# Graph attention on one core: who makes the fp16 high parts, and who makes the comparisons, in the first block

## The chip, the cores and the metric

One core of a Trainium2 chip runs the whole kernel. The metric is the device time of one execution in microseconds (us). The kernel before takes 1581.45 us (median of three runs, 1579.29 to 1581.86).

## The reference

The input `x` is 8192 x 128, `adj` is 8192 x 8192 with ones and zeros. There are 4 heads of 32 columns.

```python
h = relu(layernorm(x)); h = (h @ W).reshape(n, 4, 32)
src = einsum('nhd,d->nh', h, a[:32]); dst = einsum('nhd,d->nh', h, a[32:])
e = leaky_relu(src[:, :, None] + dst.T[None], 0.2)      # n x heads x n
attn = softmax(where(adj > 0, e, -9e15), axis=-1)
out = einsum('nhm,mhd->nhd', attn, h).reshape(n, 128)
return x + layernorm(out) * gamma + beta
```

## The kernel before

The exponential of a leaky ReLU is a product of a row factor and a column factor on either side of zero. So the kernel needs no n x n exponential. For each pair of row i and column j it needs the edge (0 or 1) and, for each head, whether src + dst is below zero. Two weighted copies of `h` (one for each side, `expU` and `expV`) are then summed by matrix products with these 0/1 or signed matrices as weights.

The rows are cut into 8 blocks of 1024, the columns into 64 tiles of 128. The main loop runs over 512 steps t, 64 tiles for each of the 8 blocks. In each step:

- Every second step VectorE turns adjacency that a DMA has loaded into fp8 edges (L635), and a transposing DMA on SyncE's queue lays them out as `edge_cols`.
- `signs(t)` compares: for each of 4 heads one 128x1024 result into `below`. `dve_signs(t)` lists the heads that VectorE does (L788); ScalarE does the rest with a steep sigmoid (L958). `below` has four buffers (`DEEP`), so ScalarE waits for the mask of step t-4 before step t.
- `masks(t)` on VectorE (L802) combines `below` and the edges into `maskB`, which has three buffers.
- `products(t)` on TensorE multiplies them with the weights of tile t in eight passes, one for each PSUM bank, that is for each 128 rows: one product with `edge_cols` (L1106), three with `maskB` (L1109) and two halves (L1112, L1114).

The weights of a tile are fp16 in two parts, high and low, and stay for all blocks. They are made during the first block, in groups g of four tiles, two groups ahead of their use. `scale(g)` on VectorE (L760) multiplies in fp32 into the two buffers `xl`, once for each side; `high(g)` on ScalarE (L942) copies each 128x528 buffer to fp16; `low(g)` on VectorE (L767) subtracts that from the fp32. In the loop `scale` stands at t % 4 == 0, before `signs(t + 1)` and `masks(t)`; `high` at t % 4 == 2 in ScalarE's loop; `low` behind `masks(t)` at t % 4 == 3, and it waits for `hi_made`. The next `scale` waits for `lo_made`. Groups 0 and 1 are made ahead of the loop from other buffers. So t = 0 to 55 carry groups 2 to 15.

The order on each engine is the order in which the code is written; the engines meet only through semaphores. GpSimd (L579 to L585) makes three small bf16 parts of a sum ahead of its loop (`mean_made`, which VectorE waits for at t = 2), and has then nothing to do in the first block; later it makes two small operations for each half block (L592, L594). At the end of a block ScalarE copies the eight banks (L971, `copy_sums`, at t % 64 == 3 of the next block), and TensorE waits for each copy before it starts that bank anew.

Of the kernel before, what the change touches and what calls it, by code (L numbers as in the profile page):

```python
# [9 lines left out]
def bass_gat_preln_kernel(nc, x, adj, W, a, gamma, beta, out):  # L10
# [82 lines left out]
    with ctx:  # L93
# [256 lines left out]

        def dve_signs(t):

            return [0] if t % 2 == 0 or t % 8 == 7 or t < NT and t % 16 == 5 else [0, 1]

        def act_signs(t):

# [147 lines left out]
        @block.gpsimd  # L504
        def _(pool):
            def chain():
                return chain_on(pool, pool_step)

            nc.gpsimd.memset(Asd, 0.0).then_inc(asd_clear, 1)
            nc.gpsimd.memset(mhalf, -0.5)  # L510
            nc.gpsimd.memset(epsc, EPS)
            nc.gpsimd.memset(ident[:, :], 0.0).then_inc(pool_step, 1)
            pool.wait_ge(pool_step, 1)
            nc.gpsimd.affine_select(out=ident[:, :], in_=ident[:, :], compare_op=ALU.not_equal, fill=1.0,
                                    base=0, pattern=[[-1, P]], channel_multiplier=1).then_inc(pool_step, 1)
            pool.wait_ge(pool_step, 2)
            pool.sem_clear(pool_step)
            nc.gpsimd.memset(tiny[:, :], 0.0).then_inc(consts_made, 1)
            nc.gpsimd.memset(mean_rows[:, :, :], 0.0).then_inc(tiny_made, 1)
            pool.wait_ge(consts_made, 1)  # L520
            for r in range(3):
                pool.wait_ge(tiny_made, r + 1)
                nc.gpsimd.memset(tiny[32 * r:32 * r + 1, :], TINY).then_inc(tiny_made, 1)
            pool.wait_ge(tiny_made, 4)
            nc.gpsimd.memset(ones[:, :], 1.0)
            nc.gpsimd.memset(haug[:, :, :, HD:HA], 1.0).then_inc(ones_made, 1)

            pool.wait_ge(ones_made, 1)

            def rstd_of(g):  # L530

                ts = slice(g * SG, (g + 1) * SG)
                pool.wait_ge(moments_made, g + 1)
                nc.gpsimd.tensor_scalar(nmr[:, ts], mv[:, ts, 0], -1.0, None, ALU.mult).then_inc(pool_step, 1)
                nc.gpsimd.tensor_tensor(vpe[:, ts], mv[:, ts, 1], epsc, ALU.add).then_inc(pool_step, 1)
                pool.wait_ge(pool_step, 2)
                nc.gpsimd.tensor_tensor(rstd[:, ts], vpe[:, ts], mhalf, ALU.pow).then_inc(pool_step, 1)
                pool.wait_ge(pool_step, 3)
                pool.sem_clear(pool_step)
                nc.gpsimd.tensor_tensor(nmr[:, ts], nmr[:, ts], rstd[:, ts], ALU.mult).then_inc(norm_made, 1)  # L540

            def sum_tiles(st):

                pool.wait_ge(h_copied, st + 1)
                now = haug[:, st * PG:(st + 1) * PG]
                if st > 1:
                    pool.wait_ge(tiles_summed, st - 1)
                nc.gpsimd.tensor_tensor(tile_sums, haug[:, 0:PG] if st == 1 else tile_sums, now, ALU.add).then_inc(tiles_summed, 1)

            for g in range(SSTEPS):  # L550
                rstd_of(g)
                if g >= 5:
                    sum_tiles(g - 4)
            for st in range(SSTEPS - 4, PSTEPS - 1):
                sum_tiles(st)
            pool.wait_ge(col_max, 3)
            nc.gpsimd.partition_all_reduce(small[:, 16:16 + 2 * H + 1], small[:, 0:2 * H + 1], P, RMAX).then_inc(all_max, 1)

            pool.wait_ge(consts_loaded, 32)
            pool.sem_inc(acc_read, 2)  # L560
            og_v = out.rearrange("(b i p) f -> b p i f", i=GIB, p=P)

            def finish(b, half, buf):

                pool.wait_ge(feat_moments, b + 2)
                step = chain()
                last = layernorm_rows(nc.gpsimd, step, buf, half, lambda: step(rstd_rows(step, buf)()))
                pool.sem_clear(pool_step)
                last().then_inc(acc_read, 1)
                pool.wait_ge(acc_read, b + 3)  # L570
                pool.dma_start(og_v[b], buf["yout"]).then_inc(y_stored, 16)

                pool.wait_ge(y_stored, b * 16 + 16)

            takes = fast(pool)
            with pool.If(takes > 0):
                pool.wait_ge(hsum_copied, 1)
                step = chain()
                step(nc.gpsimd.tensor_copy(mean_rows[0:32].rearrange("p h c -> p (h c)"), hsum[0:32]))  # L579
                step(nc.gpsimd.tensor_copy(part16, hsum[:, :]))  # L580
                step(nc.gpsimd.tensor_tensor(split[:, 0], hsum[:, :], part16, ALU.subtract))
                step(nc.gpsimd.tensor_copy(mean_rows[32:64].rearrange("p h c -> p (h c)"), split[32:64, 0]))
                step(nc.gpsimd.tensor_copy(part16, split[:, 0]))
                step(nc.gpsimd.tensor_tensor(split[:, 1], split[:, 0], part16, ALU.subtract))
                nc.gpsimd.tensor_copy(mean_rows[64:96].rearrange("p h c -> p (h c)"), split[64:96, 1]).then_inc(mean_made, 1)  # L585
                pool.sem_clear(pool_step)

                for b in range(BLOCKS):
                    for q in range(2):
                        buf = rows_last if b == BLOCKS - 1 and q == 1 else rows_buf  # L590
                        pool.wait_ge(rows_step[q], b * 9 + 7)
                        nc.gpsimd.tensor_tensor(buf["var"], buf["mv"][:, :, 1], epsc[:, 0:HB], ALU.add).then_inc(var_made, 1)  # L592
                        pool.wait_ge(var_made, b * 2 + q + 1)
                        nc.gpsimd.tensor_tensor(buf["rstd"], buf["var"], mhalf[:, 0:HB], ALU.pow).then_inc(rows_step[q], 1)  # L594
            with pool.Else():
                with pool.Fori(0, GBLOCKS) as b:

                    pool.wait_ge(x_res_loaded, b * 16 + 16)
                    finish(b, 0, ln_gen)
# [290 lines left out]
        def _(act):  # L890
# [46 lines left out]
            with act.If(takes > 0):  # L937
                def high(g, bufs):

                    for k in range(2):  # L940
                        act.wait_ge(scaled, 2 * g + k + 1)
                        nc.scalar.activation(weights[:, g * WG:(g + 1) * WG, k], bufs[k], ACT.Copy).then_inc(hi_made, 1)  # L942

                nc.scalar.activation(small[:, 46:47], epsc[:, 0:1], ACT.Sigmoid)
                for g in range(FIRST_G):
                    high(g, xw[2 * g:2 * g + 2])

                def signs(t):

                    b, k = divmod(t, NT)  # L950
                    if t == 0:
                        act.wait_ge(first_copied, 2 * H)
                    elif k == 0:
                        act.wait_ge(rows_loaded[b % 2], 32 * H * ((b + 1) // 2))
                    if t >= DEEP:
                        act.wait_ge(masks_made, t - DEEP + 1)
                    for h in act_signs(t):
                        last = nc.scalar.activation(below[:, t % DEEP, h], s_rows[b % 2][:, h], ACT.Sigmoid,  # L958
                                                    bias=steep[:, k:k + 1, h], scale=-STEEP, saturate=False)
                    last.then_inc(below_made, 1)  # L960

                def copy_sums(b):

                    if b > 0:
                        act.wait_ge(y_made_half, 2 * b)
                    for it in range(IB):
                        if it < IB - 1:
                            act.wait_ge(tile_done, b * (IB - 1) + it + 1)
                        else:
                            act.wait_ge(masks_used, (b + 1) * NT)  # L970
                        nc.scalar.activation(sums[:, it], acc_f[it], ACT.Copy).then_inc(acc_copied, 1)  # L971

                act.wait_ge(steep_made, 1)
                act.wait_ge(coefs_made, 1)
                for t in range(STEPS):
                    signs(t)
                    g = t // WG + FIRST_G
                    if g < WSTEPS and t % WG == 2:
                        high(g, xl)
                    if t >= NT and t % NT == FLUSH_K:  # L980
                        copy_sums(t // NT - 1)
                copy_sums(BLOCKS - 1)
# [167 lines left out]
```

## Time and profile before

| | us |
|---|---|
| median of three runs | 1581.45 |
| profiled execution | 1582.56 |
| its span, first to last instruction | 1580.8 |
| TensorE busy in the span | 1527.6 (97%) |
| VectorE busy | 1532.2 (97%) |
| ScalarE busy | 1502.5 (95%) |
| GpSimd busy | 107.1 (7%) |

Busy time is the time in which an engine's instructions ran. Matrix products are pipelined and their ends are modelled, so a busy TensorE is not one at its peak. A row of a timeline gives the start, the time from the first start to the last end of the instructions merged in it, the engine, the line, and how many there are. Instructions of one engine overlap a little: the next starts some 0.1 us before the one ahead has ended, so what one costs in a row of many is the distance of the starts. In brackets stands how long the engine sat idle before it and what released it.

### The profile page before, as it was taken

What the parts mean: (1) busy time and instruction counts of PE and PEld (TensorE: products, weight loads), DVE (VectorE), ACT (ScalarE), POOL (GpSimd) and SP (SyncE); (2) the same over time, 40 slices, a digit from 0 to 9 for tenths busy, and PEclk for the clock granted to TensorE, in tenths of its full rate; (3) what the DMA queues carried; (4) which work ended last, traced back from release to release, by engine and by line L of the source; (5) the groups of instructions that cost most, each with busy time, mean ns of one, the idle gap of its engine ahead of it and who ended that gap; (6) DMA issues with size and microseconds to landing.
All of it is one profiled execution on the core that took longest, in us unless ns stands there. A gap on an engine that the chain in (4) does not pass through costs nothing.

```text
span 1580.8 us, 55709 instructions
## 1 busy us (share of the span) xinstructions
PE 1527.6 (97%) x25067; PEld 1457.3 (92%) x25067; DVE 1532.2 (97%) x2049; ACT 1502.5 (95%) x1556; POOL 107.1 (7%) x94
## 2 busy tenths in 40 slices
PE   7788889999999999999999999999999999999996
PEld 7688888999999999999999999999999999999996
DVE  6799999999999999999999999999999999999997
ACT  5799999999999999999999999999999999999994
POOL 5310000010100101000000101001010101001010
PEclk7989999999999999999999999999999999999998
DMA  6578899999899999999998899899999989998861
GB/s 192 150 183 236 188 254 220 235 262 246 242 243 271 229 262 243 240 240 259 265 250 244 240 253 243 251 255 250 245 243 266 252 228 256 260 232 229 240 153 36
DMA packets 374705, 366.92 MB, mean 232 GB/s; under 512 B 276288, under 2 KB 301760, under 8 KB 374464
## 3 DMA queue, kind: packets, MB, share of 16 engines
q1 hardware_dynamic: 373424, 362.80, 87.1%
q8 instruction: 198, 3.24, 0.9%
q10 hardware_dynamic: 1040, 0.52, 0.1%
q14 instruction: 43, 0.35, 0.1%
HBM read 291.70 MB, written 4.46 MB: 187 GB/s over the span
## 4 chain that ended last, share of the span: by engine, by line
PE 83%; DVE 1%; ACT 0%; issue 0%; DVEq 0%; ACTq 0%
PE psum L1109 42%; PE psum L1106 26%; PE psum L1114 7%; PE psum L1112 7%; PE psum L1103 0%; DVE hbig L827 0%; ACT hbig L971 0%; DVE x_res L851 0%; DVE hbig L832 0%; DVE hbig L830 0%; DVE below L846 0%; DVE feat L846 0%; DVE hbig L840 0%; DVE below L840 0%; DVE feat L837 0%
## 5 line engine op out<-in xcount | busy, mean ns | idle before, releaser
L1109 PE MATMUL psum<-weights,maskB 128*128 128x132 f16 x12288 | 1404.1, 223 | 0.0
L1106 PE MATMUL psum<-weights,edge_cols 128*128 128x264 f16 x4096 | 1139.0, 278 | 28.1 <-DVE maskB L802 28.1
L1109 PEld LDWEIGHTS psum<-weights,maskB 128*128 128x128 fp8e4 x12288 | 1052.6, 98 | 66.5
L1114 PE MATMUL psum<-weights,maskB 128*128 128x66 f16 x4096 | 802.4, 196 | 0.0
L1112 PE MATMUL psum<-weights,maskB 128*128 128x66 f16 x4096 | 794.3, 194 | 0.0
L958 ACT ACTIVATE below<-s_first,steep 128x1024 fp8e4<-128x1024 f32 x676 | 708.8, 1143 | 12.9 <-DVE maskB L802 11.6
L958 ACT ACTIVATE below<-hbig,steep 128x1024 fp8e4<-128x1024 f32 x672 | 703.5, 1147 | 12.6 <-DVE maskB L802 11.4
L802 DVE TENSOR_TENSOR maskB<-below,edge_cols 128x2048 uint16<-128x2048 uint16 x512 | 627.5, 1226 | 16.1 <-PE psum L1114 10.8
L1106 PEld LDWEIGHTS psum<-weights,edge_cols 128*128 128x128 fp8e4 x4096 | 401.7, 98 | 29.7 <-issue 29.3
L1114 PEld LDWEIGHTS psum<-weights,maskB 128*128 128x128 fp8e4 x4096 | 400.3, 98 | 0.2 <-issue 0.2
L1112 PEld LDWEIGHTS psum<-weights,maskB 128*128 128x128 fp8e4 x4096 | 395.3, 97 | 0.0
L635 DVE TENSOR_SCALAR region<-region 128x2048 uint8<-128x2048 f32 x256 | 317.1, 1239 | 0.1
L788 DVE TENSOR_SCALAR below<-hbig,negd 128x1024 uint8<-128x1024 f32 x352 | 255.9, 752 | 0.0
L788 DVE TENSOR_SCALAR below<-s_first,negd 128x1024 uint8<-128x1024 f32 x348 | 253.4, 752 | 0.0
L592 POOL TENSOR_TENSOR hbig<-hbig,epsc 128x4 f32<-128x4 f32 x15 | 25.5, 1701 | 1418.3 <-DVE hbig L843 1418.3
L971 ACT ACTIVATE hbig<-psum 128x495 f32<-128x495 f32 x64 | 30.8, 576 | 10.5 <-PE psum L1114 10.5
L594 POOL TENSOR_TENSOR hbig<-hbig,mhalf 128x4 f32<-128x4 f32 x15 | 39.7, 2645 | 1.2
L1032 PE MATMUL psum<-below 128*128 128x128 f32 x128 | 32.0, 343 | 2.7 <-ACT sd L907 2.7
L898 ACT ACTIVATE weights<-weights,below 128x128 f32<-128x128 f32 x64 | 25.4, 488 | 8.4 <-POOL below L540 8.4
L905 ACT ACTIVATE hbig<-psum 128x512 f32<-128x512 f32 x16 | 8.7, 595 | 18.8 <-PE psum L1033 18.8
L1032 PEld LDWEIGHTS psum<-below 128*128 128x128 f32 x128 | 22.1, 216 | 4.0 <-issue 4.0
L1033 PEld LDWEIGHTS psum<-below 128*128 128x128 f32 x128 | 22.0, 216 | 0.0
(105 smaller groups left out, 380.6 us busy)
## 6 DMA issues: line engine op xcount, KB each, us to landing
region<-in_adj_dram SPq DMA_DIRECT2D x256, 1024.0 KB, 8.7
hbig<-sd_scratch SPq DMA_DIRECT2D x32, 256.0 KB, 7.1
s_first<-sd_scratch SPq DMA_DIRECT2D x24, 256.0 KB, 7.8
edge_cols<-region SPq DMA_TRANSPOSE x256, 5.0
x_res<-in_x_dram SPq DMA_DIRECT2D x8, 512.0 KB, 10.5
out_dram<-x_res SPq DMA_DIRECT2D x16, 256.0 KB, 7.9
weights<-in_x_dram SPq DMA_DIRECT2D x7, 512.0 KB, 7.1
weights<-in_x_dram ACTq DMA_DIRECT2D x1, 512.0 KB, 4.2
```

The costliest lines, as they stand in the source:

```text
L592: nc.gpsimd.tensor_tensor(buf["var"], buf["mv"][:, :, 1], epsc[:, 0:HB], ALU.add).then_inc(var_made, 1)
L594: nc.gpsimd.tensor_tensor(buf["rstd"], buf["var"], mhalf[:, 0:HB], ALU.pow).then_inc(rows_step[q], 1)
L635: nc.vector.tensor_scalar(rows8[:, u % NROW], adj_in[:, u % NADJ], 0.0, MINUS, ALU.is_gt, ALU.mult).then_inc(edges_made, 1)
L788: last = nc.vector.tensor_scalar(below8[:, t % DEEP, h], s_rows[b % 2][:, h], negd[:, k:k + 1, h], PLUS, ALU.is_lt, ALU.mult)
L802: nc.vector.tensor_tensor(maskB16[:, t % NMASK], below16[:, t % DEEP], cols16[:, group % 2, j].unsqueeze(1).broadcast_to([P, H, BI // 2]), ...
L958: last = nc.scalar.activation(below[:, t % DEEP, h], s_rows[b % 2][:, h], ACT.Sigmoid, bias=steep[:, k:k + 1, h], scale=-STEEP, saturate=F ...
L971: nc.scalar.activation(sums[:, it], acc_f[it], ACT.Copy).then_inc(acc_copied, 1)
L1032: nc.tensor.matmul(ph[t // 4][:, (t % 4) * F:(t % 4 + 1) * F], hnT[:, st % 2, t], Wsb, start=True, stop=True)
L1106: nc.tensor.matmul(acc_u[it][:, ::2], edge_cols[:, group % 2, j, cols], weights_all[:, k, ::2], start=k == 0, stop=False, skip_group_check ...
L1109: nc.tensor.matmul(acc[it][:, h::H], maskB[:, t % NMASK, h, cols], w[:, h::H], start=False, stop=False, skip_group_check=True)
L1112: nc.tensor.matmul(acc[it][:, 2 * H - 1::H], mB, w[:, 2 * H - 1:3 * H:H], start=False, stop=False, skip_group_check=True)
L1114: last = nc.tensor.matmul(acc[it][:, H - 1:2 * H:H], mB, w[:, H - 1::3 * H], start=False, stop=False, skip_group_check=True)
```

## The change

Two things change in the first block. `dve_signs` gives VectorE one head instead of two in all steps with t % 4 == 1 of the first block, where before it did so only with t % 16 == 5: twelve steps (1, 9, 13, 17, 25, 29, 33, 41, 45, 49, 57, 61), and ScalarE makes three comparisons there instead of two. And the fp16 high parts of groups 2 to 15, 28 copies, are made by GpSimd, behind `mean_made`, each when `scale` has made its buffer; ScalarE's calls of `high` in the loop are gone.

```diff
         def dve_signs(t):
 
-            return [0] if t % 2 == 0 or t % 8 == 7 or t < NT and t % 16 == 5 else [0, 1]
+            return [0] if t % 2 == 0 or t % 8 == 7 or t < NT and t % 4 == 1 else [0, 1]
...
                 pool.sem_clear(pool_step)
+                pool.wait_ge(mean_made, 1)
+                for g in range(FIRST_G, WSTEPS):
+                    for k in range(2):
+                        pool.wait_ge(hi_made, 2 * g + k)
+                        pool.wait_ge(scaled, 2 * g + k + 1)
+                        nc.gpsimd.tensor_copy(weights[:, g * WG:(g + 1) * WG, k], xl[k]).then_inc(hi_made, 1)
+                pool.wait_ge(hi_made, 2 * WSTEPS)
...
                 for t in range(STEPS):
                     signs(t)
                     g = t // WG + FIRST_G
-                    if g < WSTEPS and t % WG == 2:
-                        high(g, xl)
```

## Rows read from the trace of the kernel before

**Rows 1.** The page, busy time, share of the span and instructions of each engine.

```profile
PE 1527.6 (97%) x25067; PEld 1457.3 (92%) x25067; DVE 1532.2 (97%) x2049; ACT 1502.5 (95%) x1556; POOL 107.1 (7%) x94
```

**Rows 2.** Stretches: length, busy time of each engine, clock, DMA share, GB/s.

```profile
83.00:258.00 175.00, 159.72 (x2619) 151.18 (x2620) 174.55 (x207) 171.90 (x179) 3.58 (x5) 0.99 0.86 219
...
290.00:400.00 110.00, 110.00 (x1852) 105.02 (x1850) 108.66 (x135) 108.61 (x105) 4.33 (x2) 1.00 0.98 258
```

**Rows 3.** Waits, 83 to 258 us: total us, times, longest us.

```profile
PE psum L1106 <- DVE maskB L802: 28.1, 12, 13.0
POOL maskB L581 <- issue: 9.4, 1, 9.4
```

**Rows 4.** Groups of instructions, 83 to 258 us: busy us, mean ns, idle before.

```profile
L788 DVE TENSOR_SCALAR below<-s_first,negd 128x1024 uint8<-128x1024 f32 x71 | 52.1, 753 | 0.0
...
L635 DVE TENSOR_SCALAR region<-region 128x2048 uint8<-128x2048 f32 x27 | 33.2, 1230 | 0.0
...
L760 DVE TENSOR_TENSOR x_res<-hbig,feat 128x528 f32<-128x528 f32 x26 | 17.3, 705 | 0.4
L942 ACT ACTIVATE weights<-x_res 128x528 f16<-128x528 f32 x28 | 16.7, 633 | 0.9 <-DVE x_res L760 0.9
```

**Rows 5.** Timeline of VectorE, from the mask of tile 48 to that of 52.

```profile
237.15 1.22 DVE L802 TENSOR_TENSOR maskB<-below,edge_cols 128x2048 uint16<-128x2048 uint16 x1
238.28 0.75 DVE L788 TENSOR_SCALAR below<-s_first,negd 128x1024 uint8<-128x1024 f32 x1
238.94 1.22 DVE L802 TENSOR_TENSOR maskB<-below,edge_cols 128x2048 uint16<-128x2048 uint16 x1
240.08 1.41 DVE L788 TENSOR_SCALAR below<-s_first,negd 128x1024 uint8<-128x1024 f32 x2
...
249.87 1.22 DVE L802 TENSOR_TENSOR maskB<-below,edge_cols 128x2048 uint16<-128x2048 uint16 x1
```

**Rows 6.** Timeline of GpSimd.

```profile
10.01 0.21 POOL L540 TENSOR_TENSOR below<-below 128x8 f32<-128x8 f32 x1 [0.16 <-POOL below L537]
...
44.51 2.43 POOL L548 TENSOR_TENSOR x_res<-x_res,hbig 128x1056 f32<-128x1056 f32 x1
...
72.41 0.29 POOL L580 CAST maskB<-hsum 128x132 bf16<-128x132 f32 x1
...
343.18 2.89 POOL L592 TENSOR_TENSOR hbig<-hbig,epsc 128x4 f32<-128x4 f32 x1 [256.32 <-DVE hbig L843]
```

**Rows 7.** Timeline of VectorE while GpSimd runs.

```profile
45.85 2.19 DVE L635 TENSOR_SCALAR region<-region 128x2048 uint8<-128x2048 f32 x1
...
83.01 0.92 DVE L788 TENSOR_SCALAR below<-s_first,negd 128x1024 uint8<-128x1024 f32 x1
83.85 1.31 DVE L802 TENSOR_TENSOR maskB<-below,edge_cols 128x2048 uint16<-128x2048 uint16 x1
85.08 1.62 DVE L788 TENSOR_SCALAR below<-s_first,negd 128x1024 uint8<-128x1024 f32 x2
86.62 1.32 DVE L635 TENSOR_SCALAR region<-region 128x2048 uint8<-128x2048 f32 x1
```

**Rows 8.** Timeline of ScalarE, from its last wait in the block.

```profile
238.40 9.47 ACT L958 ACTIVATE below<-s_first,steep 128x1024 fp8e4<-128x1024 f32 x9 [0.87 <-DVE maskB L802]
...
248.84 25.39 ACT L958 ACTIVATE below<-s_first,steep 128x1024 fp8e4<-128x1024 f32 x24
...
284.54 3.83 ACT L971 ACTIVATE hbig<-psum 128x495 f32<-128x495 f32 x8
```

**Rows 9.** Timeline of TensorE: its last wait for a mask, and the change of block.

```profile
251.24 0.27 PE L1106 MATMUL psum<-weights,edge_cols 128*128 128x264 f16 x1 [1.19 <-DVE maskB L802]
...
285.73 0.28 PE L1106 MATMUL psum<-weights,edge_cols 128*128 128x264 f16 x1
286.09 0.29 PE L1106 MATMUL psum<-weights,edge_cols 128*128 128x264 f16 x1
...
288.79 0.28 PE L1106 MATMUL psum<-weights,edge_cols 128*128 128x264 f16 x1
```

## Prediction, made before the changed kernel ran

> **What bounds the kernel now.** I read four things in this order: the engines' busy shares, the busy times by stretch, the waits of the first block, and then single rows of VectorE, ScalarE and TensorE around the places where a wait ends. TensorE is busy for 97% of the span [rows 1], so at first sight an edit on the other three engines is worth nothing. The stretches say otherwise for the first block: from 83 to 258 us TensorE is busy 159.72 of 175 us while VectorE is at 174.55 and ScalarE at 171.90; from 290 to 400 us TensorE is at 110.00 of 110 [rows 2]. The waits of the first stretch name the cause: TensorE waited 28.1 us for the masks of L802, of which 13.0 is the single wait before the first mask; the other 15 us are 11 short waits [rows 3]. VectorE itself has next to no idle time there. So the first block up to its last such wait is VectorE's, and what VectorE gains or loses there moves the end one for one; after it TensorE runs without a gap and nothing that VectorE saves counts.
>
> Where is that switch? TensorE's last wait for a mask ends at 251.24 [rows 9], right after the L802 that starts at 249.87 [rows 5]; counting L802 from 81.88 this is tile 52 (one group of four tiles takes 12.72 us, 237.15 to 249.87). Everything on VectorE before the mask of tile 52 counts, what is behind it does not.
>
> One more place counts: the change of block. ScalarE's last wait for a mask ends at 238.40; from there it runs without a gap to the copies of the sums (L971) at 284.54 [rows 8]. TensorE needs each copy before it may overwrite that bank: a pass of one bank takes 0.36 us (285.73 to 286.09), but the next six take 2.70 (286.09 to 288.79) instead of 2.14, so it already loses 0.6 us to ScalarE there [rows 9]. ScalarE's work between its last wait and L971 is therefore on the path too.
>
> **The change, part by part.**
>
> *Comparisons off VectorE.* Tiles 1, 9, 13, 17, 25, 29, 33, 41, 45, 49, 57 and 61 lose one L788 (753 ns, [rows 4]). Started back to back it costs less: 238.28 to 238.94 is 0.66 us, and two take 1.41 against 0.75 [rows 5]. Ten of the twelve stand before the mask of tile 52: 10 x 0.66 = 6.6 us less. Tiles 57 and 61 bring nothing.
>
> *Copies off ScalarE.* 28 copies (L942, 633 ns, 16.7 us in all [rows 4]) leave ScalarE, and 12 comparisons at 1.05 us (248.84 to 284.54, 34 of them [rows 8]) come: 12.6 us. Until tile 52 ScalarE stays ahead: its 152 comparisons to tile 52 from 75.7 us end at 235, before VectorE's 250. After that it is not free. It may run four masks ahead, so signs(56) waits for mask 52. Before, it reached signs(56) 0.9 us after that mask (on its own pace since 238.40); now, without the last two copies but with VectorE's group longer, it needs 12 x 1.05 = 12.6 us from mask 48 where VectorE needs more, so it starts right at mask 52. From there to L971 it has 33 comparisons instead of 31: 251.09 + 33 x 1.05 = 285.7 against 284.54 now. TensorE's start of tile 52 is tied to the same mask, so the stall at the change of block grows by about 1.2 us.
>
> *Copies onto GpSimd.* They take 128x528 fp32 to fp16; the trace has no such instruction on GpSimd. Its own duration is harmless: the two copies of a group have the time from scale to low, a 12.72 us group less four 0.7 us operations of L760 and L767 [rows 4, 5], about 10 us. What counts is what they do to VectorE. The rows show that the two engines block one another. L635 takes 2.19 us instead of 1.23 when it starts at 45.85 in the middle of GpSimd's L548 (44.51 to 46.94): it lost 0.96 of the 1.09 us for which L548 still ran [rows 6, 7]. And in 83 to 88 us, beside five small GpSimd operations (L581 to L585, on 132 elements each), VectorE's rows are 0.92, 1.31, 1.62 and 1.32 instead of 0.75, 1.22, 1.41 and 1.23 [rows 4, 5, 7].
> Call c the time that VectorE loses to one copy. Below: 0.10 us, what a 132-element cast cost the L802 at 83.85 and the L635 at 86.62 [rows 7]; zero if it slipped wholly into gaps. Above: 1.1 us, half of L548's 2.43 (528 elements of two inputs) less the 0.13 that it did not block. Between: alone, a 132-element cast takes 0.29 and an 8-element operation 0.21 [rows 6], so 0.73 ns an element, and 528 elements hold the port for 0.39 us; four times the 0.10 is 0.40. Two-input operations on 132 elements cost VectorE 0.17 to 0.21, less than in proportion, so some of it hides. I take c = 0.37. Copies before the mask of tile 52: groups 2 to 14, 13 x 2 = 26; those of group 15 fall in a stretch where the masks are ahead (tile 56 loses its own comparison as well). 26 x 0.37 = 9.6 us more.
>
> The Trainium skill ("SBUF — State Buffer", Who interferes with whom) has it that VectorE and GpSimd share one port pair under an exclusive lock, and that whoever comes second is blocked for the whole instruction. The L635 of 2.19 us agrees. It speaks against moving a copy from ScalarE to GpSimd at all, and read to the letter it makes rival 2 below.
>
> *First group.* mean_made comes at 86.9, the copies queue behind it, and VectorE needs them at about 90; a wait of up to 0.5 us is possible once, within the range.
>
> **Sum.** -6.6 + 9.6 + 1.2 = +4.2 us. The profiled execution took 1582.56 us (span 1580.8); with it 1586.8. The median of the runs is 1581.45, 1.1 lower: forecast 1585.7. In general the shift is 26c - 5.4; it is zero at c = 0.21.
>
> **Rivals.**
> 1. *The copies slip in beside VectorE; faster.* The small casts cost it only 0.10 us. If that is a price for an instruction and not for elements, c = 0.1, and the shift is -2.8: 1578.6 (at c = 0: 1576.0). For it: L592, four elements, left VectorE's rows unchanged though it took 2.89 us itself [rows 6]; two-input operations cost less than in proportion. Against: L548's block grew with its length. It decides below c = 0.21. Chance 0.17.
> 2. *VectorE is blocked for the copy's whole record.* 0.29 + 396 x 0.73 ns = 0.58 us; 26 x 0.58 - 5.4 = +9.7: 1591.1. Against: L548 left 0.13 us of itself unblocked. Chance 0.13.
> 3. *GpSimd is starved, and low waits.* L592 took 2.89 us for four elements, and L581 stood 9.4 us before it began [rows 3, 6]. Two copies have 10 us; if the second is late by one VectorE operation of 1.2 us in each of 14 groups, 17 us come on top: about 1602. Against: 2 x 2.9 fits. Chance 0.08.
> 4. *The two cancel.* c near 0.2: 1581.5. Chance 0.12.
>
> The forecast (c from 0.30 to 0.45, +2.4 to +6.3) keeps 0.50.
>
> **How the numbers follow.** Range: rival 1 and rival 2 at its ends, 1578.5 to 1591.5; rival 3 and the lowest part of rival 1 are left out, some 0.15. Within 0.2% (about what a measurement of this kernel can tell from no change) is 3.2 us: c from 0.09 to 0.33. That takes rival 4, near half of rival 1 and a tenth from the forecast: same 0.28. Faster, the rest of rival 1 with some room for work on VectorE that I took for critical and that is not: 0.13. Slower: 0.59.
>
> **What would show it.** L942 gone from ScalarE, 28 new casts on GpSimd. Of c: the durations of L788, L635 and L802 in 90 to 258 us, longer by 0.3 to 0.45 us once for each copy; the group of four tiles about 12.8 to 13.5 us. Of the switch: TensorE's last wait near 254.5, and its count of waits as before. Of the block change: L971 starting 34.5 us behind tile 52's first product instead of 33.3, and passes of 0.47 us there preceded by a gap. I am wrong if VectorE's rows beside the copies stay at 0.75, 1.23 and 1.22 (rival 1), if L767 waits for GpSimd (rival 3), or if TensorE keeps on waiting in the second block.

## The result and the profile after

The changed kernel takes 1587.39 us (median of 16 runs, 1583.64 to 1591.30) against 1581.47 us for the kernel before (16 runs, 1578.22 to 1584.99). The ratio is 1.0042, with a 95% interval of 1.0031 to 1.0052: slower by 6.6 us, 4.9 to 8.2. The profiled execution of the changed kernel took 1583.84 us with a span of 1582.1.

The profiled execution is only 1.3 us longer than that of before, and this must be read rightly first. The runs of both kernels come in three clumps some 3 us apart. For the kernel before they are near 1578.6, 1581.8 and 1585; for the changed one near 1584.0, 1587.4 and 1590.7. Clump against clump the change costs some 5.5 us. The profiles put the difference into the setup, ahead of all that the change touches. Here are TensorE's busy times, clock (third number from the end) and DMA share between 20 and 40 us (the stretch's length, then busy us of TensorE, its weight loads, VectorE, ScalarE and GpSimd), in the kernel before:

```profile
20.00:40.00 20.00, 19.09 (x127) 18.67 (x127) 13.71 (x60) 11.51 (x31) 11.22 (x16) 0.75 0.38 152
```

and in the changed kernel:

```profile
20.00:40.00 20.00, 18.38 (x157) 17.51 (x156) 16.85 (x76) 14.34 (x39) 14.29 (x19) 0.98 0.38 151
```

In the profile of before, TensorE was granted its lower level (1.2 of 2.4 GHz) for half of this stretch, and got through 127 products; in the changed kernel's it had 2.4 GHz nearly all the time and got through 157. So the first mask (the first 128x2048 L802, L809 in the changed kernel) starts at 81.88 us there and at 77.39 here. In the profiles of the experiments below it starts anywhere from 77.9 to 84.9, and that is where the scatter lies: the profiled execution of "copies in halves" took 1590.19 us, 6.4 more than that of the changed kernel, and its first mask starts 6.4 us later; from there to the end the two take the same time. The granted clock between 10 and 60 us goes with it in all twelve profiles: where it is 0.93 the first mask starts at 77.4 to 78.5 us, at 0.83 to 0.86 at 80.7 to 82.3, at 0.76 at 83.8 to 84.9. For differences of a few us I therefore count from the first mask's start to the end of the span. That is 1498.9 us before and 1504.7 us after: +5.8. (One of the twelve removed comparisons stands ahead of the first mask, so the whole shift is some 0.7 us less: +5.1. The same 0.7 us comes off in every row of the table below whose kernel has the new rule for the comparisons: all but "copies only", "write only" and the two balanced ones.)

These are the waits of the changed kernel from 83 to 258 us (total us, times, longest us), to be held against [rows 3]:

```profile
POOL weights L592 <- DVE x_res L767: 138.0, 13, 11.5
...
PE psum L1111 <- DVE maskB L809: 17.7, 11, 2.0
ACT below L965 <- DVE maskB L809: 11.2, 10, 1.3
```

TensorE's short waits for masks have grown from 15 us in 11 to 17.7 us in 11. ScalarE, relieved of its copies, now waits 11.2 us for masks in this stretch, against 2.1 before: most of the relief goes into the added comparisons, and what is left of it into waiting. GpSimd waits for VectorE, not the other way round: no wait of L774 (the former L767, `low`) for GpSimd is in the list.

The groups of the same stretch, against [rows 4]:

```profile
L795 DVE TENSOR_SCALAR below<-s_first,negd 128x1024 uint8<-128x1024 f32 x59 | 48.5, 830 | 0.0
L642 DVE TENSOR_SCALAR region<-region 128x2048 uint8<-128x2048 f32 x27 | 38.6, 1429 | 0.0
L592 POOL CAST weights<-x_res 128x528 f16<-128x528 f32 x28 | 28.2, 1008 | 138.9 <-DVE x_res L767 138.0
```

A comparison on VectorE takes 830 ns in the mean instead of 753, an edge conversion 1429 instead of 1230. Where that sits is seen in VectorE's timeline, one group of four tiles:

```profile
114.81 1.33 DVE L767 TENSOR_TENSOR x_res<-hbig,feat 128x528 f32<-128x528 f32 x2
116.05 1.11 DVE L795 TENSOR_SCALAR below<-s_first,negd 128x1024 uint8<-128x1024 f32 x1
117.09 1.65 DVE L642 TENSOR_SCALAR region<-region 128x2048 uint8<-128x2048 f32 x1
118.65 1.21 DVE L809 TENSOR_TENSOR maskB<-below,edge_cols 128x2048 uint16<-128x2048 uint16 x1
119.78 0.74 DVE L795 TENSOR_SCALAR below<-s_first,negd 128x1024 uint8<-128x1024 f32 x1
```

with GpSimd's two copies beside it:

```profile
115.65 2.00 POOL L592 CAST weights<-x_res 128x528 f16<-128x528 f32 x2 [11.51 <-DVE x_res L767]
```

The comparison beside the first copy takes 1.11 us instead of 0.74, the edge conversion beside the second 1.65 instead of 1.22: 0.37 and 0.43 us. The same pair of numbers returns in 13 of the 14 groups, and both instructions stand ahead of the mask of the same step. In the first group, where the copies had to wait for `mean_made`, they run later and lengthen a mask (1.64 instead of 1.22 us) and a comparison (1.11).

GpSimd's record of a copy, 1.0 us, is not one block of work. The copy that starts at 115.65 begins beside the second L767, which ends at 116.14; the copy ends at 116.62, and the comparison that starts at 116.05 is the one that is longer. The second copy starts beside that comparison (to 117.17) and ends at 117.65. All 28 copies, whether their record is 0.97 or 1.50 us, end 0.48 or 0.49 us behind the end of a VectorE instruction, and the VectorE instruction that has begun by then is the one that is longer. So the first part of a record is GpSimd waiting for VectorE, and the last 0.48 us is what VectorE waits for; since a VectorE instruction starts some 0.1 us before the one ahead has ended, it loses 0.37 to 0.43 us.

At the end of VectorE's part and at the change of block, ScalarE's timeline is, against [rows 8]:

```profile
238.21 12.59 ACT L965 ACTIVATE below<-s_first,steep 128x1024 fp8e4<-128x1024 f32 x12 [1.30 <-DVE maskB L809]
251.72 24.03 ACT L965 ACTIVATE below<-s_first,steep 128x1024 fp8e4<-128x1024 f32 x23 [0.93 <-DVE maskB L809]
275.66 10.49 ACT L965 ACTIVATE below<-hbig,steep 128x1024 fp8e4<-128x1024 f32 x10
286.05 3.83 ACT L978 ACTIVATE hbig<-psum 128x495 f32<-128x495 f32 x8
```

and TensorE's, against [rows 9]:

```profile
251.84 0.27 PE L1111 MATMUL psum<-weights,edge_cols 128*128 128x264 f16 x1 [1.84 <-DVE maskB L809]
...
285.61 0.28 PE L1111 MATMUL psum<-weights,edge_cols 128*128 128x264 f16 x1
286.76 0.27 PE L1111 MATMUL psum<-weights,edge_cols 128*128 128x264 f16 x1 [0.63 <-ACT hbig L978]
```

TensorE's last wait for a mask is again that of tile 52. ScalarE now waits for that same mask until 251.72, then makes 33 comparisons, and its copies of the sums start 34.3 us later. TensorE stands 0.63 us before its second bank. With the pace of the copies behind that, the passes there take 1.5 us more than at 0.356 us each; before it was 0.55 us. (From the start of the mask of tile 52 to the end of the span, the changed kernel takes 0.7 us more than the one before.)

### The profile page after: what moved, and what is told of

The parts are those of the page before. It is cut to its first block, busy times and chain, and to the rows that moved or that the text cites. A ratio compares the mean times of both kernels' runs of the same rounds, so it can differ in the third digit from the quotient of the medians.

```text
span 1582.1 us, 55738 instructions
## 1 busy us (share of the span) xinstructions
PE 1524.6 (96%) x25067; PEld 1453.7 (92%) x25067; DVE 1535.7 (97%) x2037; ACT 1499.5 (95%) x1540; POOL 130.6 (8%) x122
## 4 chain that ended last, share of the span: by engine, by line
PE 81%; ACT 2%; DVE 1%; issue 0%; DVEq 0%; ACTq 0%
PE psum L1114 41%; PE psum L1111 25%; PE psum L1119 7%; PE psum L1117 7%; ACT below L965 2%; PE psum L1108 0%; ACT hbig L978 0%; DVE hbig L834 0%; DVE x_res L858 0%; DVE hbig L839 0%; DVE hbig L837 0%; DVE below L853 0%; DVE feat L853 0%; DVE hbig L847 0%; DVE below L847 0%
## 5 line engine op out<-in xcount | busy, mean ns | idle before, releaser
L965 ACT ACTIVATE below<-s_first,steep 128x1024 fp8e4<-128x1024 f32 x688 | 720.2, 1141 | 21.6 <-DVE maskB L809 20.7
L809 DVE TENSOR_TENSOR maskB<-below,edge_cols 128x2048 uint16<-128x2048 uint16 x512 | 622.7, 1216 | 17.5 <-PE psum L1119 14.4
L795 DVE TENSOR_SCALAR below<-s_first,negd 128x1024 uint8<-128x1024 f32 x336 | 248.3, 758 | 0.0
L978 ACT ACTIVATE hbig<-psum 128x495 f32<-128x495 f32 x64 | 30.8, 575 | 10.6 <-PE psum L1119 10.6
L592 POOL CAST weights<-x_res 128x528 f16<-128x528 f32 x28 | 28.2, 1008 | 138.9 <-DVE x_res L767 138.0
L1037 PEld LDWEIGHTS psum<-below 128*128 128x128 f32 x128 | 19.9, 196 | 4.6 <-issue 4.6
## 6 DMA issues: line engine op xcount, KB each, us to landing
x_res<-in_x_dram SPq DMA_DIRECT2D x8, 512.0 KB, 10.3
```

The costliest lines, as they stand in the source:

```text
L592: nc.gpsimd.tensor_copy(weights[:, g * WG:(g + 1) * WG, k], xl[k]).then_inc(hi_made, 1)
L795: last = nc.vector.tensor_scalar(below8[:, t % DEEP, h], s_rows[b % 2][:, h], negd[:, k:k + 1, h], PLUS, ALU.is_lt, ALU.mult)
L809: nc.vector.tensor_tensor(maskB16[:, t % NMASK], below16[:, t % DEEP], cols16[:, group % 2, j].unsqueeze(1).broadcast_to([P, H, BI // 2]), ...
L1037: nc.tensor.matmul(ph[t // 4][:, (t % 4) * F:(t % 4 + 1) * F], hnT[:, st % 2, t], Wsb, start=True, stop=True)
```

## The experiments

Each was compared with runs of the kernel before on the same chip. This table gives the ratio to before with its interval, and from each profiled execution four times counted from the start of the first mask: to the mask of tile 52, to the copies of the sums (L971 or L978), and to the end of the span, with the last one's difference to before.

| | ratio (95%) | tile 52 | copies of sums | end | against before |
|---|---|---|---|---|---|
| before | | 168.0 | 202.7 | 1498.9 | |
| changed | 1.0042 (1.0031 to 1.0052) | 173.1 | 208.7 | 1504.7 | +5.8 |
| comparisons only | 1.0060 (1.0040 to 1.0080) | 169.3 | 211.1 | 1509.3 | +10.3 |
| copies only | 1.0081 (1.0061 to 1.0101) | 178.5 | 213.2 | 1509.2 | +10.3 |
| without 57, 61 | 1.0028 (1.0013 to 1.0044) | 173.1 | 207.7 | 1504.0 | +5.1 |
| copies behind mask | 1.0030 (1.0016 to 1.0044) | 171.9 | 207.6 | 1503.6 | +4.6 |
| copies in halves | 1.0016 (1.0006 to 1.0027) | 172.7 | 208.5 | 1504.7 | +5.8 |
| copies doubled | 1.0106 (1.0090 to 1.0122) | 183.6 | 219.6 | 1515.8 | +16.9 |
| write only | 1.0037 (1.0021 to 1.0053) | 172.8 | 207.5 | 1503.7 | +4.8 |
| balanced, 58 back | 0.9991 (0.9979 to 1.0003) | 166.0 | 201.3 | 1498.1 | -0.9 |
| balanced, 66 back | 0.9986 (0.9973 to 0.9999) | 166.0 | 200.1 | 1496.1 | -2.8 |
| changed, 64 and 66 back | 1.0030 (1.0017 to 1.0043) | 173.1 | 206.6 | 1503.7 | +4.8 |

### One part alone: the comparisons

The kernel before with the new rule for the comparisons; ScalarE keeps its copies.

```diff
-            return [0] if t % 2 == 0 or t % 8 == 7 or t < NT and t % 16 == 5 else [0, 1]
+            return [0] if t % 2 == 0 or t % 8 == 7 or t < NT and t % 4 == 1 else [0, 1]
```

> Only the twelve comparisons move from VectorE to ScalarE; ScalarE keeps its 28 copies. Theory (two engines carry the first block, and ScalarE's work up to the copies of the sums is on the path): VectorE is 6.6 us lighter, but ScalarE has 194 comparisons of 1.05 us and 28 copies of 0.54 us from 75.7 us to the change of block, so its copies of the sums start near 294 instead of 284.5; TensorE stalls there. Slower than before by 8 to 10 us, about 1590. Rival (VectorE alone bounds the first block): faster by about 6 us, 1575.

Measured: 1591.08 us, slower by 9.5 us (6.3 to 12.7). The waits of 83 to 300 us (total us, times, longest us):

```profile
PE psum L1106 <- DVE maskB L802: 16.6, 13, 1.8
DVE maskB L802 <- ACT below L958: 10.5, 10, 1.2
...
PE psum L1106 <- ACT hbig L971: 6.3, 1, 6.3
```

VectorE, which in the kernel before never waited for ScalarE, now waits 10.5 us for its comparisons, and the mask of tile 52 comes no earlier (1.3 us later). At the change of block TensorE stands for 6.3 us. So the rival is refuted: two engines carry the first block, and the lighter VectorE is worth nothing unless ScalarE is relieved as well. ScalarE's copies of the sums, in its timeline, and the busy times with TensorE's clock by stretch (columns as above) show a second price:

```profile
291.77 3.82 ACT L971 ACTIVATE hbig<-psum 128x495 f32<-128x495 f32 x8
```

```profile
270.00:285.00 15.00, 15.00 (x257) 14.34 (x255) 12.47 (x14) 15.00 (x16) 0.00 (x0) 1.00 0.98 284
285.00:292.00 7.00, 1.15 (x21) 0.98 (x17) 7.00 (x9) 7.00 (x8) 0.00 (x0) 0.73 0.62 113
292.00:296.00 4.00, 3.52 (x31) 3.14 (x32) 0.48 (x1) 4.00 (x9) 0.00 (x0) 0.50 1.07 241
296.00:300.00 4.00, 4.00 (x49) 3.70 (x48) 1.94 (x3) 4.00 (x5) 0.00 (x0) 0.69 1.07 362
300.00:304.00 4.00, 4.00 (x71) 3.81 (x68) 3.54 (x4) 4.00 (x5) 0.00 (x0) 1.00 0.46 108
```

The copies of the sums began at 291.77. TensorE was busy at 2.4 GHz up to 285, stood idle, and came back at 1.2 GHz (granted clock 0.50). Nine passes of a bank then took some 0.67 us each instead of 0.36, 2.8 us on top of the wait. The pace of the copies (0.47 us) would have cost these nine passes 1.0 us in any case, so 1.8 us of it is the clock's. The expectation had not counted that.

### One part alone: the copies

The changed kernel with the old rule for the comparisons.

```diff
-            return [0] if t % 2 == 0 or t % 8 == 7 or t < NT and t % 4 == 1 else [0, 1]
+            return [0] if t % 2 == 0 or t % 8 == 7 or t < NT and t % 16 == 5 else [0, 1]
```

> Only the 28 copies move to GpSimd; the comparisons stay as before. Theory (each copy takes 0.40 us from VectorE, all 28 stand before the mask of tile 52): +11.2 us up to tile 52, less the 0.6 us stall at the change of block, which goes because ScalarE is lighter: +10.6, about 1592. In the trace L788 beside a copy 1.12 and L635 1.65 us, ScalarE idle some 20 us in the first block. Rival (ScalarE was a bound as well, so its relief pays part back): +5 us or less, 1586.

Measured: 1595.44 us, slower by 12.8 us (9.6 to 16.0); in the profiled execution +10.3. The mask of tile 52 comes 10.5 us later: 28 copies at 0.38 us. Where VectorE makes two comparisons behind `scale`, both copies fall beside comparisons and cost 0.37 us each; the pair takes 2.15 us instead of 1.41:

```profile
109.57 2.15 DVE L795 TENSOR_SCALAR below<-s_first,negd 128x1024 uint8<-128x1024 f32 x2
```

That is so in nine groups. In the changed kernel these nine steps have one comparison, the second copy falls beside the edge conversion and costs 0.43. ScalarE is idle for long stretches and does not pay any of it back (83 to 300 us):

```profile
ACT below L965 <- DVE maskB L809: 27.9, 13, 3.0
```

The 0.6 us that the expectation took off for the change of block did not come: the slower passes there still add 0.56 us. ScalarE, though lighter, waits for masks up to 275.55, and its copies of the sums start as far behind the mask of tile 52 as before (34.7 us).

The two parts alone cost some 10 us each, and together only 5 to 6 us. Each relieves the engine that the other burdens.

### The two comparisons behind tile 52

```diff
-            return [0] if t % 2 == 0 or t % 8 == 7 or t < NT and t % 4 == 1 else [0, 1]
+            return [0] if t % 2 == 0 or t % 8 == 7 or t < 56 and t % 4 == 1 else [0, 1]
```

> The changed kernel, but steps 57 and 61 keep two comparisons on VectorE. Theory (behind tile 52 VectorE's work is free and ScalarE's is not): the stall of TensorE at the change of block, 1.6 us in all, goes to nearly nothing; 1.3 to 1.6 us faster than the changed kernel, 4 to 5 us slower than before. Rival (the end is VectorE's still at tile 56 and later): 0.7 to 1.3 us slower than the changed kernel.

Measured: 1586.56 us; against the changed kernel 0.7 us shorter from the first mask to the end. The sign is the theory's, and the rival is out; the size is half. ScalarE's timeline shows why:

```profile
255.41 10.51 ACT L965 ACTIVATE below<-s_first,steep 128x1024 fp8e4<-128x1024 f32 x10 [0.93 <-DVE maskB L809]
266.77 11.74 ACT L965 ACTIVATE below<-s_first,steep 128x1024 fp8e4<-128x1024 f32 x11 [0.85 <-DVE maskB L809]
```

With two comparisons fewer ScalarE arrives earlier at the point where it needs the mask of tile 56, and waits 0.85 us there; that mask carries the comparison of step 57 again. The stall fell to the 0.55 us of the kernel before, not to nothing.

The opposite place was tried too: the changed kernel, with VectorE taking one comparison more at steps 64 and 66, past every mask that ScalarE still waits for.

```diff
-            return [0] if t % 2 == 0 or t % 8 == 7 or t < NT and t % 4 == 1 else [0, 1]
+            return [0] if t % 2 == 0 and t not in (64, 66) or t % 8 == 7 or t < NT and t % 4 == 1 else [0, 1]
```

> The changed kernel, but VectorE takes one comparison more at steps 64 and 66, so ScalarE has two fewer ahead of the copies of the sums. Theory (the growth of the stall at the change of block is ScalarE's two added comparisons): L978 starts up to 2.1 us earlier, and the time from the first mask to the end is 1.5 us shorter than the changed kernel's. Rival (ScalarE is held there by masks): below 0.5 us.

The copies of the sums start 2.1 us earlier, TensorE shows no pass over 0.40 us at the change of block, and the end comes 1.0 us sooner. Measured: 1585.94 us. Two thirds of the expected 1.5 us is there; where the rest went stays open.

### What sets the price of a copy

Three kernels change only what GpSimd does. In the first each copy is made in two halves; in the second it is made twice, the first time into a spare tile (`spare`, 128x528 fp16); in the third GpSimd, in the kernel before, only fills the spare tile at those places.

```diff
-                        nc.gpsimd.tensor_copy(weights[:, g * WG:(g + 1) * WG, k], xl[k]).then_inc(hi_made, 1)
+                        nc.gpsimd.tensor_copy(weights[:, g * WG:g * WG + 2, k], xl[k][:, 0:2]).then_inc(half_made, 1)
+                        pool.wait_ge(half_made, 2 * (g - FIRST_G) + k + 1)
+                        nc.gpsimd.tensor_copy(weights[:, g * WG + 2:(g + 1) * WG, k], xl[k][:, 2:4]).then_inc(hi_made, 1)
```

> The changed kernel, but each of GpSimd's 28 copies is made as two of 264 elements, one after the other. Theory (VectorE loses time by the element, 0.40 us for 528): within 1.5 us of the changed kernel, VectorE's rows beside a copy longer by 0.2 us twice. Rival (the price is for an instruction, 0.40 whatever its length): 11 us slower than the changed kernel, 1598.

VectorE's timeline in this kernel, the four instructions beside the four halves:

```profile
123.37 0.90 DVE L798 TENSOR_SCALAR below<-s_first,negd 128x1024 uint8<-128x1024 f32 x1
124.19 1.43 DVE L645 TENSOR_SCALAR region<-region 128x2048 uint8<-128x2048 f32 x1
125.53 1.42 DVE L812 TENSOR_TENSOR maskB<-below,edge_cols 128x2048 uint16<-128x2048 uint16 x1
126.88 0.89 DVE L798 TENSOR_SCALAR below<-s_first,negd 128x1024 uint8<-128x1024 f32 x1
```

They are longer by 0.16, 0.21, 0.21 and 0.15 us: 0.73 for a group, against 0.80 with whole copies. The third is a mask, which has two inputs from SBUF. Measured 1585.35 us; first mask to end as in the changed kernel. The price goes by elements, not by instructions. The records of the halves (0.75 us where they start beside a short instruction, 1.28 beside a long one) all end 0.26 or 0.27 us behind the end of a VectorE instruction, where it was 0.48 for a whole copy.

```diff
+                        nc.gpsimd.tensor_copy(spare[:, :], xl[k].rearrange("p t h c -> p (t h c)")).then_inc(spare_made, 1)
+                        pool.wait_ge(spare_made, 2 * (g - FIRST_G) + k + 1)
                         nc.gpsimd.tensor_copy(weights[:, g * WG:(g + 1) * WG, k], xl[k]).then_inc(hi_made, 1)
```

> The changed kernel, but GpSimd makes each copy twice, first into a spare tile, then into the weights. Theory (0.40 us of VectorE a copy, all before the mask of tile 52): 28 x 0.40 = 11.2 us slower than the changed kernel, about 1598. Rival (part of the price is a handover paid once for a group, or VectorE has slack in the block): 5 us or less.

Measured 1598.95 us. First mask to end is 11.1 us longer than in the changed kernel, and the mask of tile 52 comes 10.5 us later: 0.37 us for each added copy. VectorE has no slack in the block.

```diff
+                pool.wait_ge(mean_made, 1)
+                for g in range(FIRST_G, WSTEPS):
+                    for k in range(2):
+                        pool.wait_ge(scaled, 2 * g + k + 1)
+                        nc.gpsimd.memset(spare[:, :], 0.0).then_inc(spare_made, 1)
+                        pool.wait_ge(spare_made, 2 * (g - FIRST_G) + k + 1)
```

> The kernel before, and GpSimd fills a spare tile of 128x528 fp16 28 times, at the places where the changed kernel has its copies; the fill writes and reads nothing. Theory (the port pair is taken for reads and for writes: L788 and L635 use both sides): VectorE loses up to 0.40 us to each, up to 11 us slower than before. Rival (only reading on GpSimd blocks VectorE): as before, 1581.

Measured 1587.58 us, first mask to end +4.8 us, the mask of tile 52 +4.8, between the two expectations. That is 0.17 us a fill in the mean, but no fill costs that. GpSimd's two fills of a group, and the VectorE instructions beside them:

```profile
115.83 0.54 POOL L593 MEMSET spare<- 128x528 f16 x1 [12.10 <-DVE x_res L768]
116.45 1.02 POOL L593 MEMSET spare<- 128x528 f16 x1
```

```profile
115.62 0.70 DVE L768 TENSOR_TENSOR x_res<-hbig,feat 128x528 f32<-128x528 f32 x1
116.24 0.75 DVE L796 TENSOR_SCALAR below<-s_first,negd 128x1024 uint8<-128x1024 f32 x1
116.90 1.11 DVE L796 TENSOR_SCALAR below<-s_first,negd 128x1024 uint8<-128x1024 f32 x1
117.93 1.22 DVE L643 TENSOR_SCALAR region<-region 128x2048 uint8<-128x2048 f32 x1
```

The first fill runs beside L768, which has two inputs. It waits for nothing (0.54 us), and no VectorE instruction is longer. The second starts beside a comparison, ends 0.48 us behind that comparison's end, and the next one takes 1.11 us instead of 0.74: as much as a copy costs it. So it is in 13 of the 14 groups: nine times a comparison is longer by 0.36 us, four times an edge conversion by 0.42 (1.65 us), 4.9 us in all, and the other fill is free.

In the first group neither fill costs anything, and here the same place can be compared. A fill (first pair of lines) and a copy of the changed kernel (second pair) both start 0.3 us into an edge conversion, and a mask is next on VectorE:

```profile
83.55 1.51 POOL L593 MEMSET spare<- 128x528 f16 x1
84.50 1.21 DVE L810 TENSOR_TENSOR maskB<-below,edge_cols 128x2048 uint16<-128x2048 uint16 x1
```

```profile
82.42 1.50 POOL L592 CAST weights<-x_res 128x528 f16<-128x528 f32 x1
83.37 1.64 DVE L809 TENSOR_TENSOR maskB<-below,edge_cols 128x2048 uint16<-128x2048 uint16 x1
```

Both GpSimd instructions take the same time, but the mask beside the fill keeps its 1.21 us and the mask beside the copy takes 1.64. So writing alone blocks a comparison or an edge conversion as long as a copy does, and leaves a mask alone.

The last one moves the copies: GpSimd waits for the group's first mask too.

```diff
                         pool.wait_ge(scaled, 2 * g + k + 1)
+                        pool.wait_ge(masks_made, WG * (g - FIRST_G) + 1)
```

> The changed kernel, but GpSimd's copies of a group wait for the mask of the group's first tile (L802) as well, so they run beside later VectorE instructions. Theory (a copy takes its 0.40 us wherever it falls, and only those before the mask of tile 52 count): 26 instead of 28 copies count, 0.8 us faster than the changed kernel up to tile 52; VectorE's total in the block is the same. Rival (the price depends on the neighbour: the place behind a mask is free, or takes a whole instruction): 11 us faster or several us slower.

Measured: 1586.51 us; first mask to end 1.2 us shorter than the changed kernel, tile 52 also 1.2 us earlier. The two copies cost the instructions beside them what they cost in the old place (1.11 and 1.64 us). The first one starts beside a comparison, lets the group's second mask go ahead, and only then blocks the next comparison; its record grows to 2.13 us:

```profile
96.53 2.13 POOL L593 CAST weights<-x_res 128x528 f16<-128x528 f32 x1 [7.37 <-DVE maskB L810]
```

```profile
96.95 1.22 DVE L810 TENSOR_TENSOR maskB<-below,edge_cols 128x2048 uint16<-128x2048 uint16 x1
98.09 1.11 DVE L796 TENSOR_SCALAR below<-s_first,negd 128x1024 uint8<-128x1024 f32 x1
```

 So the place hardly sets the price of a copy, but it decides how many copies count: 26 instead of 28, which is 0.8 us. The other 0.4 us of the 1.2 is the neighbour: in six groups both copies now fall beside comparisons (0.74 us) and no longer beside a comparison and an edge conversion (0.80).

### A finer balance without GpSimd

The rows show VectorE as the bound up to tile 52, with ScalarE close behind. In the kernel before, three more comparisons can move (steps 13, 29, 45), and one can come back at the change of block. The first attempt gave it back at step 58, the second at 66; the diff shows the second, the first has `t != 58` in its place.

```diff
-            return [0] if t % 2 == 0 or t % 8 == 7 or t < NT and t % 16 == 5 else [0, 1]
+            return [0] if t % 2 == 0 and t != 66 or t % 8 == 7 or t < 56 and t % 8 == 5 else [0, 1]
```

> The kernel before with its copies on ScalarE, and a finer balance of the comparisons: steps 13, 29 and 45 lose one on VectorE as well, step 58 gets one back from ScalarE. Theory (VectorE to tile 52, then ScalarE to the copies of the sums): VectorE 3 x 0.66 = 2.0 us lighter before the mask of tile 52, and ScalarE, with one comparison less behind it, removes the 0.6 us stall at the change of block: 2.5 us faster than before, 1579. Rival (ScalarE, 3.1 us heavier before tile 52, becomes the bound): no faster than before.

> As the balanced kernel without GpSimd copies (steps 13, 29 and 45 lose a comparison on VectorE), but the one given back to VectorE is at step 66 instead of 58. Theory (ScalarE waits for the masks up to 63 before the copies of the sums, so VectorE work at 58 delays what it should speed up, work at 66 does not): the first block is 2.0 us shorter as there, and the 0.6 us stall at the change of block goes too: last part from the first mask 2.5 us shorter than before; 1.6 us shorter than with step 58. Rival (the stall is set by TensorE's own pass or by the copies' 0.47 us pace alone): as with step 58, 0.9 us shorter than before.

Both bring the mask of tile 52 forward by 2.0 us. With step 58 only 0.9 us is left at the end, since ScalarE waits for a later mask, ahead of which the added VectorE work stands. The slower passes at the change of block, which were to go, grew from 0.55 to 0.94 us:

```profile
260.87 5.31 ACT L958 ACTIVATE below<-s_first,steep 128x1024 fp8e4<-128x1024 f32 x5 [0.29 <-DVE maskB L802]
266.93 6.35 ACT L958 ACTIVATE below<-s_first,steep 128x1024 fp8e4<-128x1024 f32 x6 [0.75 <-DVE maskB L802]
```

With step 66 ScalarE runs through, TensorE shows no slow pass at the change of block, and 2.8 us is left:

```profile
250.66 25.05 ACT L958 ACTIVATE below<-s_first,steep 128x1024 fp8e4<-128x1024 f32 x24
275.62 9.46 ACT L958 ACTIVATE below<-hbig,steep 128x1024 fp8e4<-128x1024 f32 x9
284.98 3.83 ACT L971 ACTIVATE hbig<-psum 128x495 f32<-128x495 f32 x8
```

Measured: 1580.91 us (ratio 0.9991, which includes 1) and 1579.27 us (ratio 0.9986, interval 0.9973 to 0.9999). The second is the fastest of all kernels here; its interval just excludes 1, and overlaps that of the first, so the 1.9 us between the two rest on one profile each, not on the medians.

## Why the prediction was right

The time forecast was 1585.7 us, +4.2 us; measured were 1587.39 us and +4.9 to +8.2 us. The direction and the mechanism are right and the time lies well within the range, but the forecast is a little low: +4.2 lies just below the measured interval. Step by step:

- *What bounds the first block.* Right. The comparisons alone made the mask of tile 52 no earlier, and the copies alone delayed it by nearly all they cost: VectorE up to tile 52 with ScalarE just behind. The last wait of TensorE for a mask is at tile 52 in both profiles.
- *Ten comparisons of 0.66 us.* Right. From the first mask on there are nine, 6.0 us; the mask of tile 52 comes 5.1 us later, which leaves 11.1 us for the copies; 14 groups at 0.80 us in the rows are 11.2. The balanced kernels give the same 0.66 (three comparisons, 2.0 us). Between "copies only" and the changed kernel the nine bring only 5.4 us, because a comparison taken away moves a copy beside the edge conversion, 0.06 us dearer, in each of nine groups. The prediction had no such term.
- *c = 0.37 us.* A little low: 0.37 and 0.43 in the rows, 0.40 in the changed kernel, 0.38 in the kernel with the copies alone. The working (elements times 0.73 ns, and the cast of 132 elements beside L802) gave 0.39 and 0.40; the deduction for a hidden part was too large. (The 0.73 ns doesn't follow from the two rows named: 0.29 less 0.21 us over 124 elements is 0.65 ns, or 0.34 us for 528. It takes 0.20 us for the small operation, which others of its kind in that trace show. The blocked times of a whole and a half copy, 0.48 and 0.26 us, give 0.83 ns.) One c for all places is a mean: it is 0.37 beside a comparison and 0.43 beside an edge conversion or a mask.
- *26 copies.* This step failed. The copies of group 15 were said to fall where the masks are ahead. They start as soon as `scale` has run, at t = 52, and they lengthen the comparison and the edge conversion that stand before the mask of that same step. So 28 count. The kernel with the copies behind the mask shows the 26 and is 1.2 us shorter. With 28 x 0.40 = 11.2, and the 0.9 us measured at the change of block in place of 1.2, the sum is 11.2 - 6.6 + 0.9 = 5.5 us. The two copies too few and the slightly low c made the forecast 1.6 us too low, and the stall put too high gave back 0.3 of it; that part of the agreement is luck.
- *The change of block.* Right in mechanism: ScalarE waited for the mask of tile 52 and its copies of the sums began 34.3 us behind it. Forecast 1.2 us more of stall, measured 0.9 (1.5 against 0.55). Taking the two comparisons away at steps 64 and 66 removed the stall.
- *Rivals.* The first (price by instruction, copies slip in) is refuted by the halves, and by the rows; the second (the whole record is blocked) by the rows: a copy's record is 1.0 us and it costs 0.40. Its idea that GpSimd blocks VectorE for as long as it works is closer than its number: what is not blocked is the time in which GpSimd itself waits for VectorE. The third did not happen: `low` never waited for GpSimd in the changed kernel. The fourth needed c near 0.2.
- *Setup.* The text compared one profiled execution with a median and did not see that the setup moves both by 3 us and more. That is the largest part of the scatter of the runs, and it hides most of the loss between the two profiled executions.

What remains: the ratio gives 6.6 us and the clumps and the profiles 5.1 to 5.5. The clumps are not filled alike: 1 of the 16 runs of before lies in the slowest, and 4 of the changed kernel. In the 66 other runs of the kernel before, made beside the experiments, 17 lie there, the same share as the changed kernel's. So nothing here says that the change makes the slow setup more frequent. The mean of the changed kernel's 16 runs is 6.5 us above that of the first 16 of before, and 5.1 above that of the 66 others (other sessions and chips, so a rough comparison): the 6.6 us is probably in part chance in how the clumps were filled.

## What to carry to other kernels

Before moving work to an idle GpSimd, look at how long VectorE's rows are while GpSimd runs: here each 528-element copy took 0.40 us from a VectorE that was full, and ScalarE spent 11 us of the block waiting for VectorE. GpSimd's own records don't give that price, since they contain its waiting. Where two engines are both near the bound, price each half of a swap on the engine that receives it; either half alone cost some 10 us. And follow the relieved engine to the next point where somebody needs it (here the copies of the sums): giving one comparison back at step 66 instead of 58 was worth 1.9 us in the profiles.

## What the runs showed of the hardware

GpSimd's blocking of VectorE goes by elements: 0.37 to 0.43 us for a 528-element fp32 to fp16 copy, 0.15 to 0.21 us for half of one. The copy's own record (0.97 us, 1.50 or 2.13) is longer because it begins with GpSimd's wait for VectorE; the last 0.48 us (0.26 for a half) is the blocked time. A fill of the same tile, which reads nothing, blocks a comparison or an edge conversion for 0.36 or 0.42 us, and a mask or L768, which have two inputs, not at all (1.21 and 0.70 us).

The lock that the Trainium skill describes ("SBUF — State Buffer", Who interferes with whom) fits this. The page has the second comer blocked for the whole of the other's instruction, and a VectorE instruction with two SBUF inputs contend with a GpSimd instruction that reads SBUF and not with one that only writes it. Here the mask was blocked by a copy (1.64 instead of 1.22 us) and by half a copy (1.42), and not by a fill in the same place (1.21). That comparison rests on one place in each kernel. In one point the runs differ from the page, which gives the lock to whichever of the two issues first: with the copies behind the mask, a copy was waiting at 96.53, and the mask that started at 96.95 still went ahead of it, so in 13 groups. When a waiting copy gets its turn the runs don't show.

TensorE's clock makes a long stall dearer than its length: after 6.3 us of waiting, following a stretch at 2.4 GHz, the next products ran at 1.2 GHz, which cost some 1.8 us more. In the changed kernel, after a wait of 0.63 us at the same place, the clock stayed at 2.4 GHz (1.00 from 285 to 295 us) and the passes at 0.47 us, the pace of the copies. But a shorter wait can lower it too. In the first block of the changed kernel, behind a wait of 1.97 us for a mask that ended at 225.47:

```profile
225.50:228.90 3.40, 3.40 (x31) 3.04 (x32) 3.40 (x5) 3.40 (x4) 0.00 (x0) 0.50 1.04 375
```

It cost nothing that shows at the end: TensorE was short of masks in that stretch, and the slower products used up its next wait, which is missing at 238 us.
